# Queries and keys by DMA into stacks of high and low parts, one product per head

**Profile.** How to read it: one execution, slowest core, us unless ns; L and a number is a source line. 1 busy time by engine, 2 the same in 40 slices (tenths; PEclk the granted TensorE clock), 3 DMA queues, 4 the chain that set the end, 5 groups by cost and what they waited for, 6 DMA issues and landing times.

```text
span 1603.3 us, 37460 instructions
## 1 busy us (share of the span) xinstructions
PE 1438.6 (90%) x12200; PEld 1036.9 (65%) x12200; DVE 1377.4 (86%) x2682; ACT 1157.5 (72%) x2168; POOL 1026.4 (64%) x1210
## 2 busy tenths in 40 slices
PE   4889999999999999999999999999838888899998
PEld 3667776776777677767776677677623444566665
DVE  4888888888888888888888888888849999788887
ACT  5777777777777777777777777777635665677876
POOL 6677777767676767676767776777538884233332
PEclk9999999999999999999999999999969999999999
DMA  4011110111001101110110111110023331155445
GB/s 126 29 34 34 40 41 32 32 42 39 32 32 42 39 32 32 48 32 32 32 48 32 32 37 44 32 32 24 21 72 119 105 105 66 53 158 156 144 145 158
DMA packets 99014, 95.68 MB, mean 60 GB/s; under 512 B 6816, under 2 KB 98720, under 8 KB 98976
## 3 DMA queue, kind: packets, MB, share of 16 engines
q1 hardware_dynamic: 98976, 95.19, 18.6%
HBM read 61.61 MB, written 33.55 MB: 59 GB/s over the span
## 4 chain that ended last, share of the span: by engine, by line
PE 48%; ACT 19%; issue 16%; DVE 14%; POOL 1%; DMA 1%; ACTq 0%; SPq 0%; POOLq 0%; DVEq 0%
ACT kT_hi L530 9%; PE psum L792 8%; PE psum L750 8%; PE psum L869 8%; ACT q_ops L538 7%; PE psum L898 6%; PE psum L778 6%; PE psum L779 5%; DVE acc_max L1132 4%; DVE kT_lo L962 3%; DVE m_neg L989 3%; ACT xn L569 2%; PE psum L668 2%; PE psum L670 2%; PE psum L669 2%
## 5 line engine op out<-in xcount | busy, mean ns | idle before, releaser
L551 ACT ACTIVATE probs<-psum 120x512 f32<-120x512 f32 x512 | 297.6, 595 | 190.6 <-PE psum L779 168.4
L396 POOL TENSOR_TENSOR kh_hi<-kT_hi,half_mask 128x480 fp32r<-128x480 f32 x256 | 244.9, 989 | 189.5 <-ACT kT_hi L530 189.5
L989 DVE TENSOR_REDUCE m_neg<-psum 128x4 f32<-128x480 f32 x512 | 321.3, 648 | 14.0 <-PE psum L750 3.5
L750 PE MATMUL psum<-kh_hi,q_ops 128*128 128x480 f32 x512 | 223.1, 437 | 85.2 <-DVE v_pair L971 76.6
L869 PE MATMUL psum<-xqT,w1q 128*128 (+1 forms) x1024 | 256.9, 385 | 26.5 <-DVE acc_max L1132 19.1
L778 PE MATMUL psum<-q_ops,kh_hi 128*120 128x256 f32 x1024 | 270.9, 290 | 1.6 <-DVE x_max L1018 1.4
L779 PE MATMUL psum<-q_ops,kh_lo 128*120 128x256 f32 x1024 | 261.8, 281 | 0.0
L404 POOL TENSOR_TENSOR kh_lo<-kT_lo,half_mask 64x480 fp32r<-64x480 f32 x256 | 246.7, 983 | 0.0
L1003 DVE RECIPROCAL r_den<-psum 128x256 f32<-128x256 f32 x128 | 223.9, 1750 | 1.0 <-PE psum L792 1.0
L750 PEld LDWEIGHTS psum<-kh_hi,q_ops 128*128 128x128 f32 x512 | 97.0, 189 | 189.1 <-POOL kh_hi L396 92.7
L656 ACT ACTIVATE h_i<-psum,hid_bias,hid_scale 128x512 int16<-128x512 f32 x256 | 178.3, 780 | 55.0 <-PE psum L869 45.4
(11 more groups left out here) (162 smaller groups left out, 3297.6 us busy)
## 6 DMA issues: line engine op xcount, KB each, us to landing
x_t<-x_dram SPq DMA_DIRECT2D x64, 512.0 KB, 4.1
x_t<-in_x SPq DMA_DIRECT2D x64, 256.0 KB, 2.8
x_dram<-xres SPq DMA_DIRECT2D x64, 256.0 KB, 2.1
out<-y_t SPq DMA_DIRECT2D x32, 512.0 KB, 3.2
ctx_t<-in_ctx SPq DMA_DIRECT2D x64, 120.0 KB, 2.5
w_raw<-in_L_ffn_w SPq DMA_DIRECT2D x2, 1024.0 KB, 10.2
w_raw<-in_L_xattn_Wk SPq DMA_DIRECT2D x1, 256.0 KB, 3.8
w_raw<-in_L_xattn_Wv SPq DMA_DIRECT2D x1, 256.0 KB, 4.1
```

The lines of the kernel that those rows point to most:

```text
L396: last = pool.tensor_tensor(kh_hi[:, par, c, h], kT_hi[:, c, h].bitcast(F32).unsqueeze(1).to_broadcast([P, HH, KEYS]), half_mask[:].unsque ...
L551: act.activation(probs[0:KEYS, c, hl:hl + 2], bank[B_ST[p % 2]][0:KEYS].rearrange("k (e s) -> k e s", e=2), ACT.Exp, scale=SCALE).then_inc ...
L750: pe.matmul(bank[B_S[u % 2]][:, 0:HH * KEYS], q_ops[:, par, c, h, 0, t * P:(t + 1) * P], kh_hi[:, par, c, h].rearrange("p h k -> p (h k)") ...
L989: dve.tensor_reduce(m_neg[:, par, t, h:h + 4], bank[B_S[u % 2]][:, 0:HH * KEYS].rearrange("p (h k) -> p h k", h=HH), AX.X, ALU.max, negate ...
```

**Starting point.**

| | before |
|---|---|
| median of three runs | 1605.42 us |
| profiled execution / its span | 1605.06 us / 1603.3 us |
| PE, PEld busy | 1438.6 us (90%), 1036.9 us (65%) |
| DVE, ACT, POOL busy | 1377.4 us (86%), 1157.5 us (72%), 1026.4 us (64%) |
| in 400 to 740 us: PE, DVE, ACT, POOL busy of 340 us | 314.40, 300.77, 257.22, 243.81 us |
| in 400 to 740 us: DMA share, rate | 0.11, 36 GB/s |

**Computes.**

```python
def attention(Q, K, V, Wq, bq, Wk, bk, Wv, bv, Wo, bo):      # 16 heads of 16
    q = split_heads(Q @ Wq + bq); k = split_heads(K @ Wk + bk); v = split_heads(V @ Wv + bv)
    P = softmax(einsum('bhqd,bhkd->bhqk', q, k) / sqrt(16))
    return merge_heads(einsum('bhqk,bhkd->bhqd', P, v)) @ Wo + bo

def ffn(x, w1, b1, w2, b2):        # quant_linear: uint8 inputs with one scale over the tensor, int8 weights
    return quant_linear(relu(quant_linear(x, w1, b1)), w2, b2)

# x (64, 256, 256), ctx (64, 120, 256), f32; w1 (1024, 256), w2 (256, 1024)
x = x + tanh(g_xattn) * attention(layernorm(x), ctx, ctx, ...)
x = x + tanh(g_ffn) * ffn(layernorm(x), ...)
```

**Patch.** Queries and keys leave PSUM in full rows of 128 partitions (high and low part), are saved to DRAM, and come back by DMA into `q_stack` and `k_stack`: 96 rows hold three blocks of 32 rows (queries high, low, high against keys high, high, low), and 16 more rows hold the maxima against a selecting pattern. A head's scores are then one product. Even and odd heads are interleaved on the rows, which the host prepares in the weights; keys are projected for two batches at once, and the context arrives transposed from the host. Each value column has a column of ones beside it, so that one product gives output and denominator; denominators go by DMA to a compact tile, their reciprocals to DRAM and back onto the rows. Queries and inputs are made one batch earlier, and the residual one batch later. The diff below is cut to the lines of the new version; what they replace is in the kernel above.

```diff
+    r_dram = nc.dram_tensor("r_dram", [2, 4, 2, CH * SEQ], F32).ap()
+    q_dram = nc.dram_tensor("q_dram", [2, 2, CH, P, SEQ], F32).ap()
+    k_dram = nc.dram_tensor("k_dram", [2, 2, CH, P, 2 * KEYS], F32).ap()
...
+        xn = sa("xn", [P, QT, D])
...
+        q_nat = sa("q_nat", [P, 2, CH, SEQ], F32R)
+        k_nat = sa("k_nat", [P, 2, CH, 2 * KEYS], F32R)
+        q_stack = sa("q_stack", [STACK + HEADS, RING, PAIRS, SEQ], F32R)
+        k_stack = sa("k_stack", [STACK + HEADS, 2, PAIRS, 2, 2, KEYS], F32R)
+        m_row = sa("m_row", [HEADS, 2, SEQ], F32R)
+        v_one = sa("v_one", [P, RING, HEADS, DK, 2])
...
+        od = sa("od", [P, 2, 2, CH, SEQ])
+        den_c = sa("den_c", [HALF, 2, HALF])
+        rden_c = sa("rden_c", [HALF, 2, HALF])
+        r_rows = sa("r_rows", [P, 2, CH, SEQ])
+        o_f = sa("o_f", [P, CH, SEQ])
...
+            for i in range(-2, 2 * RING):
+                step(i, i % RING, i // RING)
+            with eng.Fori(2, BATCH // RING - 1) as j:
                 for k in range(RING):
                     step(j * RING + k, k, j)
+            for i in range(BATCH - RING, BATCH + 5):
                 step(i, i % RING, i // RING)
...
+            def maxima_stacked(b, r, par):
+                sp.wait_ge(m_ready, b + 1)
+                sp.dma_start(q_stack[STACK:STACK + HEADS, r].bitcast(F32),
+                             m_row[:, par].bitcast(F32).unsqueeze(1).to_broadcast([HEADS, PAIRS, SEQ])).then_inc(m_landed[par], 16)
+            def queries_saved(b, par):
+                sp.wait_ge(q_lo, b + 1)
+                sp.dma_start(q_dram[par].rearrange("l c p s -> p l c s"), q_nat[:].bitcast(F32)).then_inc(q_saved[par], 16)
+            def queries_stacked(r, par, nth):
+                sp.wait_ge(q_saved[par], 16 * nth + 16)
+                for block, part in enumerate((0, 1, 0)):
+                    sp.dma_start(q_stack[block * ROWS:(block + 1) * ROWS, r].bitcast(F32),
+                                 q_dram[par, part].rearrange("c (j x) s -> x (c j) s", x=ROWS)).then_inc(q_landed[par], 16)
+            def keys_saved(pair, par):
+                sp.wait_ge(k_lo, pair + 1)
+                sp.dma_start(k_dram[par].rearrange("l c p k -> p (l c) k"),
+                             k_nat[:].bitcast(F32).rearrange("p l c k -> p (l c) k")).then_inc(k_saved, 16)
+            def keys_stacked(pair, par):
+                sp.wait_ge(k_saved, 16 * pair + 16)
+                for block, part in enumerate((0, 0, 1)):
+                    rows = k_dram[par, part].rearrange("c (j x e) k -> e x (c j) k", e=2, j=4)
+                    for e in range(2):
+                        sp.dma_start(k_stack[block * ROWS + e:(block + 1) * ROWS:2, par, :, e].rearrange("x j b k -> x j (b k)").bitcast(F32),
+                                     rows[e]).then_inc(k_landed[par], 16)
+            def denominators(b, par):
+                sp.wait_ge(od_first, b + 1)
+                sp.wait_ge(od_second, b + 1)
+                sp.dma_start(den_c[:, par, :],
+                             od[1:P:ROWS, par].rearrange("j g c (q t) -> j (g c q) t", t=HALF)).then_inc(den_landed[par], 16)
+            def reciprocals_saved(b, par):
+                sp.wait_ge(rden_b, b + 1)
+                sp.dma_start(r_dram[par].rearrange("j g (q t) -> (j g q) t", t=HALF), rden_c[:, par, :]).then_inc(r_saved[par], 16)
+            def odd_heads_moved(par, nth):
+                sp.wait_ge(den_landed[par], 16 * nth + 16)
+                sp.dma_start(od[1:P:2, par, 0], od[0:P:2, par, 1]).then_inc(o_moved[par], 16)
+            def reciprocals_spread(b, par, nth):
+                if later(b, 2):
+                    sp.wait_ge(norm_done, b - 1)
+                sp.wait_ge(r_saved[par], 16 * nth + 16)
+                for g in range(2):
+                    sp.dma_start(r_rows[g:P:2, par].rearrange("p c s -> p (c s)"),
+                                 r_dram[par, :, g].unsqueeze(1).to_broadcast([4, DK, CH * SEQ])).then_inc(r_landed[par], 16)
+            def step(i, r, turn):
+                par, other = r % 2, 1 - r % 2
+                if exists(i, -1):
+                    maxima_stacked(i - 1, slot(r, -1), other)
+                if exists(i, -4):
+                    store(i - 4, r)
+                if exists(i, 1) and r % 2 == 1:
+                    keys_saved(halved(r, turn, 1), ((r + 1) // 2) % 2)
+                if exists(i, -1) and exists(i, 3):
+                    sp.wait_ge(xres_ready, i)
+                    load_x(i + 3, slot(r, 3))
+                if exists(i, 1):
+                    queries_saved(i + 1, other)
+                if exists(i, 1) and r % 2 == 1:
+                    keys_stacked(halved(r, turn, 1), ((r + 1) // 2) % 2)
+                if exists(i, 1):
+                    queries_stacked(slot(r, 1), other, halved(r, turn, 1))
+                if r % 2 == 0 and exists(i, 4):
+                    sp.wait_ge(ct_lo, halved(r, turn, 2) + 1)
+                    load_ctx(i + 4)
...
+                if exists(i, -2):
+                    denominators(i - 2, par)
+                if exists(i, -2):
+                    reciprocals_saved(i - 2, par)
+                    odd_heads_moved(par, halved(r, turn, -2))
+                    reciprocals_spread(i - 2, par, halved(r, turn, -2))
+            batches(sp, step)
...
+            def context_low(pair, par):
+                pool.wait_ge(ct_hi, pair + 1)
+                pool.tensor_tensor(ctxT_lo[:, par], ctx_t[:], ctxT_hi[:, par].bitcast(F32), ALU.subtract).then_inc(ct_lo, 1)
+            def normalised_output(b, par, nth):
+                pool.wait_ge(o_moved[par], 16 * nth + 16)
+                pool.wait_ge(r_landed[par], 32 * nth + 32)
+                if later(b, 1):
+                    pool.wait_ge(o_lo_b, b)
+                pool.tensor_tensor(o_f[:], od[:, par, 0], r_rows[:, par], ALU.mult).then_inc(norm_done, 1)
+            def o_low(b):
+                pool.wait_ge(o_hi_b, b + 1)
+                pool.tensor_tensor(o_lo[:], o_f[:], o_hi[:].bitcast(F32), ALU.subtract).then_inc(o_lo_b, 1)
             def step(i, r, turn):
+                par, other = r % 2, 1 - r % 2
+                if exists(i, -1):
+                    residual_base(i - 1, slot(r, -1), turned(r, turn, -1))
+                if exists(i, 2):
+                    rstd(i + 2, par)
+                    first_normalised(i + 2, par, slot(r, 2))
+                if r % 2 == 0 and exists(i, 2):
+                    context_low(halved(r, turn, 2), ((r + 2) // 2) % 2)
                 if exists(i, -3):
+                    normalised_output(i - 3, other, halved(r, turn, -3))
+                    o_low(i - 3)
...
+            def queries_high(b, before, nth):
+                act.wait_ge(q_done, b + 1)
+                if later(b, 1):
+                    act.wait_ge(q_saved[before], 16 * nth + 16)
+                for c in range(CH):
+                    last = act.activation(q_nat[:, 0, c], bank[B_Q][:, c * SEQ:(c + 1) * SEQ], ACT.Identity, bias=bq_c[:, c:c + 1])
+                last.then_inc(q_hi, 1)
+            def keys_high(pair):
+                act.wait_ge(k_done, pair + 1)
+                if later(pair, 1):
+                    act.wait_ge(k_saved, 16 * pair)
+                for c in range(CH):
+                    last = act.activation(k_nat[:, 0, c], bank[B_K][:, c * 2 * KEYS:(c + 1) * 2 * KEYS],
+                                          ACT.Identity, bias=bk_c[:, c:c + 1])
+                last.then_inc(k_hi, 1)
...
+            def heads_kept(b, par, c, done):
+                act.wait_ge(pv_done_h, b * 2 + (c + 1))
+                if later(b, 2):
+                    act.wait_ge(norm_done, b - 1)
+                act.activation(od[:, par, :, c], bank[B_O[c]].rearrange("p (g s) -> p g s", g=2), ACT.Copy).then_inc(done, 1)
+            def o_high(b):
+                act.wait_ge(norm_done, b + 1)
+                if later(b, 1):
                     act.wait_ge(op_done, b)
+                act.activation(o_hi[:], o_f[:], ACT.Copy).then_inc(o_hi_b, 1)
+            def max_rows(b, par, nth):
+                act.wait_ge(mt_done, b + 1)
+                if later(b, 2):
+                    act.wait_ge(m_landed[par], 16 * nth)
+                act.activation(m_row[:, par], bank[B_MT][0:HEADS, 0:SEQ], ACT.Copy).then_inc(m_ready, 1)
...
+                par, other = r % 2, 1 - r % 2
+                if exists(i, 1):
+                    queries_high(i + 1, par, halved(r, turn, 0))
+                if exists(i, 2):
+                    second_normalised(i + 2, par, slot(r, 2))
+                if r % 2 == 0 and exists(i, 2):
+                    context_high(halved(r, turn, 2), ((r + 2) // 2) % 2)
                 for p in range(PAIRS):
                     if exists(i, -1):
                         exp_pair(i - 1, p)
+                    if p == 1 and exists(i, -2):
+                        heads_kept(i - 2, par, 1, od_second)
+                    if p == 3 and exists(i, -3):
```

(182 more changed lines are left out.)

468 lines of the change are left out of this document (110 added, 358 removed).

**Outcome.** Slower: a run takes 19.8% more time than it did.

The kernel after takes 1923.11 us (median of four runs, 1916.13 to 1925.08) against 1604.92 us for the kernel before on the same chip: a ratio of 1.1975, 95% interval 1.1941 to 1.2009. It is 318 us slower. The profiled execution has a span of 1914.3 us.

The account below looks back on a forecast made before the run. A per-batch loop through the in-order DMA queue was taken to bound the kernel: 17 to 18 us, mean about 19 with keys, 1.3 more than before; over 66 batches +86 us, plus about 10, gives 1700 us, range 1460 to 1850.

Parts of the forecast that it names:

- Main cause: In the shared in-order queue, denominators of batch i-2 are issued behind the stacks of i+1, and DVE waits for them, closing a loop.
- Engine work falls: On PE and DVE: PE loses some 5 of 16 us a batch, DVE comes to about 11; engine work alone allows 13 to 14.
- The start of the loop: First term of the batch loop: query projection, copies and residual statistics, 4.2 us.
- The store, load and query save: Second term of the batch loop: x2 store, x load and query save, 1 MB with two fixed parts, some 5 us.
- the query stacks, the context and the denominators, 4 to 5: Third term of the batch loop: these transfers in the one in-order queue take 4 to 5 us.
- 2.2 MB more a batch: DMA traffic the change adds per batch, all issued by one in-order queue; 0.8 us taken per 256 KB with a deep queue.
- closed the loop with 4.1 us: Last term of the batch loop: reciprocal, two maxima of 0.65 us, input low parts, transposition and output projection, 4.1 us.
- The keys: In every second batch, saving and stacking keys adds 1.2 MB of DMA, some 3.7 us.
- The ends of the first phase: Four more fill and drain steps around the batches add about 10 us.
- The way to the other side: Small transfers don't stand behind large ones: denominators land some 4 us sooner, a batch takes 15.2 us, kernel near 1450 us; faster 0.4.
- Issue time on the queue's engine: Follow-up case: issuing ahead of the denominators is on the loop; three more issues a batch cost +85 us, about 2010 us.
- DMA engines that are too full: Follow-up rival: shared DMA engines have too much to move, so a second queue brings nothing, not below 1790 us; no chance given.

**Why the prediction was wrong.**

I forecast a slower kernel, 1700 us with a range of 1460 to 1850; it takes 1923. The direction and the mechanism held, and the size was far off.

- **Main cause, as foreseen.** In the kernel after, DVE waits 233.1 us in 26 batches, 9.0 us each, for 16 KB of denominators that the one in-order queue issues behind the stacks; the batch grew from 17.69 to 22.3 us. With the denominators issued ahead of the stacks the kernel took 1807.65 us. With the denominators, the reciprocals and the maxima issued from ACT's queue, bytes unchanged, it took 1684.59 us: 239 of the 318 us lost came from where and when these short transfers, and the waits that stand before them, are placed in the queues' lists.
- **Engine work falls, as foreseen, and doesn't matter.** I put DVE at 11 us a batch; it is 146.59 us in 340 us, 9.6 us a batch at 22.3 us. PE is at 13.6 us (207.83 us in the same stretch), above the 11 that I had, with a part of it at the lower clock. Both have long waits, 9.0 us and 7.6 us a batch (205.8 us of PE's in 27 batches), so their savings lie off the path.
- **The start of the loop was right.** From the query projection to the x2 store I had 4.2 us: 4.1 us in the chain (719.93 to 724.00). The store, load and query save I had at 5: 4.9 us (703.30 to 708.21).
- **The step that failed: "the query stacks, the context and the denominators, 4 to 5".** The chain shows 6.3 us (708.21 to 714.55). I took 0.8 us for each 256 KB with a deep queue, which no run shows. With half of the query stacks left out, 384 KB less, the kernel took 1807.53 us, 1.8 us a batch less, or 1.2 us for each 256 KB. The two stores of the kernel before, 2.1 us for 256 KB and 3.2 us for 512 KB, had given 1.1. The bytes were low as well: I had 2.2 MB more a batch, and by the rates it is 2.5 (3.1 against 0.64).
- **A term that was missing: the clock.** I closed the loop with 4.1 us; it took 5.4 (714.55 to 719.93). While PE waits, its granted clock falls (0.80 of full over 400 to 740 us), and the output projection, which follows the wait at once, runs at 0.21 us a product, the lower clock of 1.2 GHz, in place of 0.12: 12 products, 1.1 us. With 36 products more a batch to fill the wait, the clock was at 0.92 and the kernel took 1882.07 us, 41 us less.
- **The keys were put too high.** I had 3.7 us for saving and stacking them in every second batch. By the chain they add 2.6: 3.5 us more from the save's landing to that of the denominators (9.9 us, 728.05 to 737.92, against 6.3), but 0.9 us less ahead of it (724.00 to 728.05 against 703.30 to 708.21).
- **The sum.** By the chain a batch without keys takes 20.8 us (699.15 to 719.93) and one with keys 23.4 (719.93 to 743.35), 22.1 in the mean. My terms were 17.3 to 18.3 and 3.7 more with keys, so their mean was 19.2 to 20.2; I went on with 19, which made the forecast some 40 us lower than my own terms at their middle. The ends of the first phase cost 18.5 us against the 10 that I had.
- **The way to the other side** was that short transfers don't stand behind long ones, with 15.2 us a batch. They do: 4.26 us from issue to landing behind the stacks, 2.42 us behind half of the query stacks, 1.7 us for 16 KB with nothing long ahead. Even with the second queue a batch took 18.2 us: DVE still waited 1.9 us a batch for the denominators and 3.0 us for ACT's high part of the inputs (97.7 us in 33 batches).

Two rivals are out. Issue time on the queue's engine: three more issues a batch of the same bytes changed nothing (1923.0 us). DMA engines that are too full: with the second queue the same bytes moved at a DMA share of 0.67 in place of 0.53.

What stays open: of the 123 us that the second queue brought beyond the earlier denominators, I can't say how much is the earlier issue of the maxima, how much the quicker landing of the reciprocals and how much the waits taken out of the first queue's list, where with the denominators ahead 7.0 us in every second batch went on ACT's copy of the heads. The last 79 us against the kernel before weren't taken apart. Neither was the rate at which the stacks' bytes move.

**What to carry to other kernels.**

Before moving work from an engine to DMA, write down the loop that the new transfers close, with each landing as a term, and what stands ahead of every short transfer in its in-order queue. Here a 16 KB transfer that an engine waits for landed only when the 1 MB ahead of it was through. Issued ahead of the bulk it brought 115 us, but then the queue stood for the transfer's own source with the bulk behind it; on a second queue, with two other short ones, it brought 239 us. Freed engine time was worth nothing where such a loop set the pace, and the idle PE also lost clock.

**What the runs showed of the hardware.**

- Issuing overlaps with moving: with 1.4 us more of issuing ahead of it, the landing of the denominators came no later (6.33 us after the first query stack, against 6.34).
- The 128 KB of maxima, one row of 1 KB read eight times for each of 16 partitions, land after 3.1 us (median) where the spread of the reciprocals was not issued in the 3 us before. With that spread, twice 128 KB, less than 3 us ahead they take 4.9 us in the same queue, and 5.25 us where it is in another queue. 128 KB between other partitions (`od<-od`, 64 rows) take 2.1 us, and 4.3 us where they are issued right behind the stacks.
- Extra products with an unused result raised the granted clock from 0.80 to 0.92 and made the kernel 41 us faster; a run of products on the chain follows them.
